# Two turns ahead of a tile's products, two scores ahead of the later queries, and a semaphore of its own for the first output weights

## The chip, the cores and the metric

The kernel runs on the eight cores of one Trainium2 chip. Each core does one half of one of four batches; the cores do not talk to each other. A core has five engines with an instruction stream each: TensorE (PE in the profile; its weight loads are PEld), VectorE (DVE), ScalarE (ACT), GpSimd (POOL) and SyncE (SP), which here only issues DMAs. ScalarE issues a few DMAs too (ACTq in the profile). The engines meet through semaphores: an instruction raises one when it is done, and another engine waits until it has reached a number. The metric is the time in microseconds of the slowest core.

## The reference

Four transformer blocks with 256 columns run one after the other over x (4 batches, 512 tokens). Each does adaptive layer norm, self-attention, adaptive layer norm, attention to a short context of 64 tokens, adaptive layer norm and a feed-forward. Cut to its core:

```python
# block 0 and, with other biases and gelu, block 2: 16 heads of 16 columns
h = ln(x) * (1 + sc1) + sh1
q, k, v = split(h @ Wqkv + bqkv)
x = x + attn(q, k, v) @ Wos + bos
h = ln(x) * (1 + sc2) + sh2
x = x + attn(h @ Wq + bq, context @ Wk + bk, context @ Wv + bv) @ Woc + boc
h = ln(x) * (1 + sc3) + sh3
x = x + gelu(h @ W1 + b1) @ W2 + b2
# block 1: 16 heads of 64 columns, rotary positions on queries and keys
x = attn(a, a, sa_wq, sa_wkv, sa_wo) + sa_bo + x          # a = adaln(x)
x = attn(a, ln(context), ca_wq, ca_wkv, ca_wo) + ca_bo + x
x = gelu(adaln(x) @ ff_w1 + ff_b1) @ ff_w2 + ff_b2 + x
# block 3: per-head layer norm of q and k, gated residuals, gated feed-forward
```

The scale and shift rows come from the condition vector, through `mods`, a matrix of 6400 rows that is multiplied and added up on the fly.

## The kernel before

**Stages.** `program` builds ten stages and lets each engine run its part of all ten in order: `setup`; `attend_self`, `attend_context_and_feed_forward` (block 0); `attend_wide`, `attend_wide_context_and_feed_forward` (block 1); `attend_self`, `attend_context_and_feed_forward` (block 2); `attend_own`, `attend_context`, `feed_forward_gated` (block 3). I call the context part of blocks 0 and 2 a narrow context (heads of 16 columns) and that of block 1 the wide context (64 columns). No planner sets the order: within a stage the order of each engine's instructions is the order in which the code writes them down, and semaphores hold the engines together.

**Tiles.** The 512 tokens are four tiles of 128. The layer norm gives rows in `work` (L381), TensorE turns a tile into PSUM (`pe_turn`, L406), and ScalarE scales and shifts it into `hT` (`act_modulate`, L416), where the next products read it. A stage begins with the turns and modulations of the stage before (`front`).

**Setup.** SP issues, in this order: cond, ctx, the vectors, the first rows of `mods`, x, `L0_Wqkv` (five DMAs), `L0_Wos` (two), two bias rows spread over all partitions (L214), the rest of the block's `mods`, and rotary tables. `Wqkv`, `Wos` and the two rows count on one semaphore, `weights_in`. In the first `attend_self` TensorE waits for all of it (`pe.wait_ge(*loaded)`) before the first products of queries and keys (L1028). The first scores are L813. VectorE adds a bias row to v (L1124), GpSimd adds the other to x (L337), and `Wos` is read at the end of the stage (L1082).

**Keeping the clock.** `keep_clock(bank, n)` (L159) issues n bf16 products of 128x512 that nobody reads; the code puts them where TensorE would idle.

**Narrow context.** Queries of tokens 0 to 255 and 256 to 511 are made in two halves (`project_queries`, L1576) and copied with their bias by ScalarE (L1641). There are eight steps, two for each tile. A step m is: score (TensorE, L1555), maximum, subtraction (VectorE, L1211, L1217), exp (ScalarE, L1198), sum, reciprocal (VectorE, L1221, L1223), division (GpSimd, L1235; the last on VectorE), turn (TensorE, L1193), copy (ScalarE, L1204), product with v (TensorE, L1562). Steps 0 to 3 read the first half's queries. TensorE's loop issues score j, turn j-3, product j-4 and, every second time, an output projection (L1568).

**Feed-forward.** TensorE makes 16 hidden pieces (`pe_up`, L1410; eight for each half of the tokens), ScalarE applies the function (L1424), and `pe_down(t)` (L1418) makes tile t of the output. The end of its order is: `pe_up` up to the last piece, `pe_down(2)`, turns of tiles 0 and 1 for the next stage, `pe_down(3)`. In block 2 the next stage's input is made in another way (`own`).

**Wide context.** Queries come in four groups p. For each, TensorE makes products (L2288), VectorE rotates them into four terms (`rotate`, L1919), GpSimd joins the terms (`join`, L1926, L1927), and four DMAs move the group into `stack` (`stack_queries`, L2234). ScalarE issues groups 0 and 2, SP groups 1 and 3, and after that SP issues the weights `down`. ScalarE then copies v from PSUM (L2413). TensorE waits for the keys' DMAs, for the rotation and for all v copies, and then runs its eight steps (scores L2325). Steps 0 and 1 read groups 0 and 1, step 2 needs groups 2 and 3.

## Time and profile before

| | |
|---|---|
| median of 3 runs | 694.01 us (693.61 to 710.57) |
| the profiled execution | 693.61 us |
| its span on the slowest core (core 2) | 691.8 us |
| spans of the eight cores | 686.4 to 691.8 us |
| busy on core 2: TensorE, VectorE, ScalarE, GpSimd | 634.4, 405.8, 300.1, 203.7 us |
| chain that ended last: TensorE, VectorE, ScalarE, DMA | 72%, 15%, 5%, 2% |

The time of a run lies 1.8 us over the span of its slowest core, since the span counts from the first to the last instruction. The profile is one execution. Its timeline gives, for each run of like instructions, the start, the length, and in brackets the time the engine was idle before it and who ended that. The chain of waits is followed back from the last instruction; the profile says in it what each step was released by.

### The profile page before, as it was taken

To read this page: it belongs to the slowest core of one execution; us is meant where nothing else is said; L and a number is where in the kernel's file an instruction comes from. 1 tells how busy PE (TensorE), PEld (TensorE's weight loads), DVE (VectorE), ACT (ScalarE), POOL (GpSimd) and SP (SyncE) were. 2 spreads that over 40 slices of the span, in tenths; PEclk is the share of its full clock that TensorE was granted. 3 is DMA by queue.
4 is the path that set the end of the run, shared out by engine and by line. 5 is a ranking of instruction groups with operands and counts; after the bars stand their busy time and mean duration, and the time that the engine had idled before them with its cause. 6 is when DMAs were issued, how large, how long until landed. Compare 5 with 4: busy or idle time off the path is not lost.

```text
span 691.8 us, 10699 instructions; the slowest of 8 cores (686.4 to 691.8 us)
## 1 busy us (share of the span) xinstructions
PE 634.4 (92%) x4142; PEld 399.0 (58%) x4142; DVE 405.8 (59%) x866; ACT 300.1 (43%) x647; POOL 203.7 (29%) x201
## 2 busy tenths in 40 slices
PE   4799998889999899999977899899999799999898
PEld 2344435468743566668837788544435378554467
DVE  5286645882482777762387453586644945773732
ACT  2246563462204766662103452355553463545331
POOL 4400002340284766662262233700002331100310
PEclk9899999999999999999998999999999999999999
DMA  6330003231099400000964024030004100100500
GB/s 152 95 92 1 1 1 108 83 123 69 0 128 138 153 1 3 1 1 27 245 131 95 1 66 147 2 102 1 1 1 127 53 1 1 38 2 1 183 0 16
DMA packets 32050, 41.37 MB, mean 60 GB/s; under 512 B 3520, under 2 KB 25344, under 8 KB 32000
## 3 DMA queue, kind: packets, MB, share of 16 engines
q1 hardware_dynamic: 31360, 39.64, 23.1%
q10 hardware_dynamic: 640, 1.05, 0.9%
q8 instruction: 33, 0.54, 0.3%
q14 instruction: 17, 0.14, 0.1%
HBM read 33.08 MB, written 0.26 MB: 48 GB/s over the span
## 4 chain that ended last, share of the span: by engine, by line
PE 72%; DVE 15%; ACT 5%; DMA 2%; issue 2%; SPq 2%; POOL 2%; DVEq 0%; ACTq 0%; POOLq 0%
PE ps L813 7%; PE ps L836 6%; PE ps L1410 6%; PE ps L1418 5%; PE ps L850 5%; PE ps L2048 4%; PE ps L2030 4%; PE ps L2023 4%; PE ps L2063 4%; DVE stack L898 3%; DVE work L1217 2%; PE ps L159 2%; PE ps L1459 2%; DVE small L1211 2%; PE ps L2055 2%
## 5 line engine op out<-in xcount | busy, mean ns | idle before, releaser
L898 DVE TENSOR_REDUCE stack<-ps 128x1 f32<-128x512 f32 x160 | 98.5, 682 | 30.8 <-PE ps L813 30.8
L398 POOL TENSOR_TENSOR small<-small,power 128x1 f32<-128x1 f32 x40 | 23.4, 586 | 309.3 <-DVE small L377 303.3
L942 ACT ACTIVATE work<-ps 128x512 f32<-128x512 f32 x160 | 82.3, 605 | 53.0 <-PE ps L836 53.0
L1999 POOL TENSOR_TENSOR work<-work,small 128x512 f32<-128x512 f32 x64 | 65.8, 1039 | 36.5 <-DVE small L2160 36.5
L813 PE MATMUL ps<-stack 32*128 32x512 f32 x320 | 72.0, 633 | 2.3 <-DVE stack L1139 2.1
L836 PE MATMUL ps<-stack 32*128 32x512 f32 (+1 forms) x384 | 59.7, 548 | 1.8 <-DVE stack L905 0.9
L416 ACT ACTIVATE hT<-ps,shift,scale 128x128 f32<-128x128 f32 x80 | 31.0, 455 | 60.7 <-PE ps L406 60.7
L2150 DVE TENSOR_REDUCE small<-ps 128x1 f32<-128x512 f32 x64 | 41.1, 684 | 20.7 <-PE ps L2023 20.4
L358 DVE TENSOR_TENSOR x<-ps,x 128x256 f32<-128x256 f32 x36 | 15.2, 423 | 64.8 <-PE ps L1418 34.7
L2104 ACT ACTIVATE work<-ps,small 128x512 f32<-128x512 f32 x64 | 43.4, 683 | 21.2 <-DVE small L2150 21.2
L813 PEld LDWEIGHTS ps<-stack 32*128 32x128 f32 x320 | 29.1, 183 | 28.1 <-DVE stack L898 13.4
L1418 PE MATMUL ps<-w,work 128*128 128x256 f32 x192 | 43.4, 381 | 1.8 <-ACT work L1424 1.8
L1410 PE MATMUL ps<-hT,w 128*128 128x256 f32 x192 | 43.6, 380 | 1.0 <-ACT hT L416 1.0
L159 PE MATMUL ps<-identb 128*128 128x512 bf16 x158 | 42.7, 389 | 0.0
L850 PE MATMUL ps<-work,values 128*32 128x512 f32 (+1 forms) x384 | 38.3, 526 | 2.9 <-ACT work L942 2.7
L1235 POOL TENSOR_TENSOR work<-work,small 128x512 f32<-128x512 f32 x24 | 25.0, 1042 | 52.6 <-DVE small L1223 52.6
L1418 PEld LDWEIGHTS ps<-w,work 128*128 128x128 f32 x192 | 35.9, 190 | 7.6 <-ACT work L1424 1.9
L1410 PEld LDWEIGHTS ps<-hT,w 128*128 128x128 f32 x192 | 35.8, 190 | 6.3 <-issue 1.7
L836 PEld LDWEIGHTS ps<-stack 32*128 32x128 f32 x384 | 27.4, 183 | 17.5 <-issue 5.6
L2030 PEld LDWEIGHTS ps<-ident,work 128*128 128x128 f32 x256 | 27.4, 140 | 17.5 <-issue 11.5
L2030 PE MATMUL ps<-ident,work 128*128 128x128 f32 x256 | 35.0, 279 | 2.3 <-DVE work L1978 2.3
L2023 PE MATMUL ps<-stack 64*128 64x512 f32 x128 | 35.9, 639 | 1.4 <-ACT work L2104 1.4
(211 smaller groups left out, 1099.9 us busy)
## 6 DMA issues: line engine op xcount, KB each, us to landing
stack<-work SPq DMA_DIRECT2D x16, 256.0 KB, 11.4
w<-in_L_w SPq DMA_DIRECT2D x3, 1024.0 KB
stack<-in_mods SPq DMA_DIRECT2D x1, 2304.0 KB, 15.3
stack<-in_mods SPq DMA_DIRECT2D x2, 1024.0 KB, 12.8
w<-in_L_W SPq DMA_DIRECT2D x2, 1024.0 KB, 8.3
w<-in_L_ff_w SPq DMA_DIRECT2D x2, 1024.0 KB, 7.7
w<-in_L_W_fc SPq DMA_DIRECT2D x2, 1024.0 KB, 8.2
rows<-in_rows SPq DMA_DIRECT2D x12, 128.0 KB, 8.5
```

The costliest lines, as they stand in the source:

```text
L159: self.nc.tensor.matmul(self.ps[:, bank, :], self.identb, self.identb.unsqueeze(1).broadcast_to([P, 4, P]), start=True, stop=True)
L813: matmul(bank, self.q[rows, g, i * P:(i + 1) * P], self.keys[rows, g, :], start=True, stop=True, tile_position=(32 * a, 0)).then_inc(self. ...
L836: last = matmul(bank[:, n * self.queries:(n + 1) * self.queries], self.keys[rows, g, tile * P:(tile + 1) * P], self.q_less_max[rows, g % 2 ...
L850: last = matmul(ring.at(("weighed", g))[32 * a:32 * a + 32, 0:self.queries], self.v[:, tile, n, :], self.probs[:, n % 8, tile, 0:self.quer ...
L898: vector.tensor_reduce(self.less_max[:, g % 2, i, at:at + 1], ring.at(("score", s, a)), axis=AX.X, op=ALU.max, negate=True).then_inc(self. ...
L942: k.nc.scalar.activation(self.probs[:, n % 8, i * per:(i + 1) * per, 0:self.queries], src, ACT.Exp, scale=NARROW ** -0.5).then_inc(self.ex ...
L1410: last = k.nc.tensor.matmul(k.ps[:, self.up_banks[n % 4], 0:OWN], k.weight(self.up)[:, c, m * P:(m + 1) * P], k.hT[:, c, half * OWN:(half ...
L1418: last = k.nc.tensor.matmul(self.bank(t), self.hidden[:, m, t * P:(t + 1) * P], k.weight(self.down)[:, m, :], start=m == 0, stop=m == FC - 1)
L1999: nc.gpsimd.tensor_tensor(probs[:, m % SLOTS, :], probs[:, m % SLOTS, :], inverse[:, m:m + 1].broadcast_to([P, T]), ALU.mult).then_inc(div ...
L2023: matmul(k.ps[:, (2 * n + r) % 4, :], q_st[half, slot, i * P:(i + 1) * P], k_st[half, slot, :], start=True, stop=True).then_inc(scores.sem, 1)
L2030: last = nc.tensor.transpose(k.ps[:, 4 + m % 2, i * P:(i + 1) * P], probs[:, m % SLOTS, i * P:(i + 1) * P], k.ident)
L2104: nc.scalar.activation(probs[:, m % SLOTS, :], k.ps[:, m % 4, :], ACT.Exp, bias=less_max[:, m % 4:m % 4 + 1], accum_out=sums[:, m:m + 1]). ...
```

## The change

1. In `setup`, the rows and `L0_Wos` get the semaphore `first_rows_and_output_weights_in`; the rows are issued before `Wos`. TensorE waits for it at the end of the first `attend_self`, VectorE before the v bias, GpSimd before the bias of x. `keep_clock` in `setup` issues 9 and 4 products instead of 6 and 2.
2. In the narrow contexts scores 0 and 1 are issued before the second half's queries, and ScalarE's exps 0 and 1 before that half's copies. The four clock products before the second half go, and three at step 2 become two at step 3.
3. In the feed-forwards of blocks 0 and 1 the turns of tiles 0 and 1 stand before `pe_down(2)`.
4. In the wide context SP issues groups 1 and 2, ScalarE groups 0 and 3, the latter behind the v copies. The second join of group 3 is made by VectorE. TensorE waits for the v copies at step 4 only, and there are clock products before the steps (6), at step 2 (4) and at step 3 (3).

```diff
@@ -464,6 +464,8 @@
     ahead = k.ahead(ahead)
+    first_in = k.semaphore("first_rows_and_output_weights_in")
+    first_rows = [k.rows[:, 2 * ((k.stage + 1) % 2) + n, :] for n in range(2)]
 
@@ -489,6 +491,10 @@
         k.load_ahead(sp, ahead)
+        for n, name in enumerate(("L0_bv_self", "L0_bos")):
+            r = ROWS.index(name)
+            sp.dma_start(first_rows[n], ins["rows"][r:r + 1, :].broadcast_to([P, D])).then_inc(first_in.sem, 16)
+        k.load(sp, "L0_Wos", first_in)
         rest.sp_load(sp)
@@ -532,10 +538,10 @@
         pe.wait_ge(*copied.at(1))
-        k.keep_clock(3, 6)
+        k.keep_clock(3, 9)
         for t in range(2):
             tail.pe_turn(pe, t)
-        k.keep_clock(3, 2)
+        k.keep_clock(3, 4)
 
@@ -980,14 +986,15 @@
 
-def attend_self(k, front, ahead, context, w, bias_at, w_out, norm, mods, first=0):
+def attend_self(k, front, ahead, context, w, bias_at, w_out, norm, mods, first=0, with_weights=True):
 
...
     moved = [None, *(k.semaphore(f"keys_moved_{g}") for g in range(1, GROUPS))]
-    heads, tail = SelfNarrow(k, context, T, moved, first), Tail(k, norm, front, bias=True, banks=(0, 1, 2, 3))
+    rows_in = k.loaded() if with_weights else k.semaphore("first_rows_and_output_weights_in").at(64)
+    heads, tail = SelfNarrow(k, context, T, moved, first), Tail(k, norm, front, bias=True, banks=(0, 1, 2, 3), row_in=rows_in)
     ahead, loaded, v_bias = k.ahead(ahead), k.loaded(), k.row(0)
@@ -1073,6 +1080,7 @@
         heads.pe(pe, beside)
+        pe.wait_ge(*rows_in)
         pe.wait_ge(*back_in.at(1))
@@ -1132,7 +1140,7 @@
 
-        dve.wait_ge(*loaded)
+        dve.wait_ge(*rows_in)
         take_values(0)
@@ -1144,6 +1152,8 @@
         s.passed(n)
+    if not with_weights:
+        k.semaphore("first_rows_and_output_weights_in").passed(64)
     mods.passed()
@@ -1550,7 +1560,8 @@
             i, u = divmod(m, 2)
-            pe.wait_ge(*q_ready.at(2 * (1 + i // 2)))
+            if m >= 2:
+                pe.wait_ge(*q_ready.at(2 * (1 + i // 2)))
             heads.pe_bank_free(pe, m)
@@ -1569,7 +1580,8 @@
         def project_queries(half):
-            k.keep_clock(6 + half, 4)
+            if half == 0:
+                k.keep_clock(6, 4)
             pe.wait_ge(*front.modulated.at(2 * C * (half + 1)))
@@ -1583,12 +1595,15 @@
         front.pe_turn(pe, 3)
+        pe.wait_ge(*q_ready.at(2))
+        score(0)
+        score(1)
         project_queries(1)
         for j in range(steps + 5):
-            if j == 2:
-                k.keep_clock(6, 3)
-            if j < steps:
+            if 2 <= j < steps:
                 score(j)
+            if j == 3:
+                k.keep_clock(6, 2)
             if 3 <= j < steps + 3:
@@ -1615,13 +1630,13 @@
             pe.wait_ge(*own.row_in.at(3))
+        if not own:
+            after.pe_turn(pe, 0)
+            after.pe_turn(pe, 1)
         ffn.pe_down(pe, 2)
...
             own.pe_turn(pe, 1)
-        else:
-            after.pe_turn(pe, 0)
-            after.pe_turn(pe, 1)
         ffn.pe_down(pe, 3)
@@ -1636,6 +1651,9 @@
             front.act_modulate(act, 2 * half + 1)
+            if half == 1:
+                heads.act_exps(act, 0)
+                heads.act_exps(act, 1)
             act.wait_ge(*product.at(half + 1))
@@ -1645,7 +1663,7 @@
         for j in range(steps + 5):
-            if j < steps:
+            if 2 <= j < steps:
                 heads.act_exps(act, j)
@@ -2189,7 +2207,7 @@
         "product", "k_product", "rotated", "k_rotated", "joined", "k_joined", "v_product", "v_ready", "cleared", "rotary_loaded")
-    k_in, o_in = k.semaphores("k_in_0", "o_in")
+    k_in, o_in, joined_last = k.semaphores("k_in_0", "o_in", "joined_last")
     q_in = [k.semaphore(f"group_in_{g}") for g in range(GROUPS)]
@@ -2227,7 +2245,9 @@
     def stack_queries(engine, p):
-        engine.wait_ge(*joined.at(2 * p + 2))
+        engine.wait_ge(*joined.at(2 * p + 2 if p < 3 else 7))
+        if p == 3:
+            engine.wait_ge(*joined_last.at(1))
         for r in range(2):
@@ -2249,7 +2269,7 @@
                 sp.dma_start(k_st[at:at + 32, :, :, r * M:(r + 1) * M].rearrange("p i g t -> p (i g) t"), k_both[r * 64:(r + 1) * 64, a, :, :]).then_inc(k_in.sem, 16)
-        for p in (1, 3):
+        for p in (1, 2):
             stack_queries(sp, p)
@@ -2262,7 +2282,10 @@
             pool.wait_ge(*turned.at(4 * p + 4))
-            join(k, lambda i: terms[:, p % 2, i, :], lambda a: q_both[:, p, a, :], joined)
+            if p < 3:
+                join(k, lambda i: terms[:, p % 2, i, :], lambda a: q_both[:, p, a, :], joined)
+            else:
+                nc.gpsimd.tensor_tensor(q_both[:, p, 0, :], terms[:, p % 2, 0, :], terms[:, p % 2, 1, :], ALU.subtract).then_inc(joined.sem, 1)
         tail.pool_bias(pool)
@@ -2343,10 +2366,14 @@
 
+        pe.wait_ge(*turned.at(4 * GROUPS))
+        k.keep_clock(0, 6)
         pe.wait_ge(*k_in.at(64))
-        pe.wait_ge(*turned.at(4 * GROUPS))
-        pe.wait_ge(*v_ready.at(4))
         for j in range(steps + 6):
+            if j in (2, 3):
+                k.keep_clock(j, 4 if j == 2 else 3)
+            if j == 4:
+                pe.wait_ge(*v_ready.at(4))
             if j < steps:
@@ -2371,9 +2398,9 @@
             ffn.pe_up(pe, n)
-        ffn.pe_down(pe, 2)
         after.pe_turn(pe, 0)
         after.pe_turn(pe, 1)
+        ffn.pe_down(pe, 2)
         ffn.pe_down(pe, 3)
@@ -2393,6 +2420,8 @@
                 turn_keys()
+        dve.wait_ge(*turned.at(4 * GROUPS))
+        nc.vector.tensor_tensor(q_both[:, 3, 1, :], terms[:, 1, 2, :], terms[:, 1, 3, :], ALU.add).then_inc(joined_last.sem, 1)
         tail.dve_coefficients(dve)
@@ -2403,14 +2432,14 @@
             front.act_modulate(act, t)
-        for p in (0, 2):
-            stack_queries(act, p)
+        stack_queries(act, 0)
         act.wait_ge(*cleared.at(2))
...
                 nc.scalar.activation(v[half, 4 * u:4 * u + 4, a, :], src, ACT.Copy).then_inc(v_ready.sem, 1)
+        stack_queries(act, 3)
 
@@ -2436,7 +2465,7 @@
             ffn.act_up(act, n)
-    for s, c in ((product, GROUPS), (k_product, 1), (turned, 4 * GROUPS), (k_turned, 4), (joined, 2 * GROUPS), (k_joined, 2), (v_product, 2), (v_ready, 4),
+    for s, c in ((product, GROUPS), (k_product, 1), (turned, 4 * GROUPS), (k_turned, 4), (joined, 2 * GROUPS - 1), (joined_last, 1), (k_joined, 2), (v_product, 2), (v_ready, 4),
                  (cleared, 2), (rotary_in, 32), (k_in, 64), (o_in, steps), (k.late_in, 48)):
@@ -2469,10 +2498,10 @@
             return MOD_AT["L3"] + C * i
-        start = setup(k, norm0(0), ["L0_Wqkv", "L0_Wos", (0, "L0_bv_self"), (1, "L0_bos")])
+        start = setup(k, norm0(0), ["L0_Wqkv"])
 
         context = Context(k, ["L0_Wk", "L0_Wv"], None, "L0_Wk", "L0_Wv", ("L0_bk", 0), "L0_bv")
-        self0 = attend_self(k, start.tail, ["L0_Wq", "L0_Woc", (1, "L0_boc")], context, "L0_Wqkv", 0, "L0_Wos", norm0(1), rest_of_mods(k))
+        self0 = attend_self(k, start.tail, ["L0_Wq", "L0_Woc", (1, "L0_boc")], context, "L0_Wqkv", 0, "L0_Wos", norm0(1), rest_of_mods(k), with_weights=False)
         context0 = attend_context_and_feed_forward(k, self0.tail, ["L1_sa_wq", "L1_sa_wk", "L1_sa_wv", (1, "L1_sa_bo")], context, "L0_Wq", ("L0_bq", 0), "L0_Woc", norm0(2),
```

## Rows read from the trace of the kernel before

**Rows 1.** The page: busy time of each engine, share, instructions.
```profile
PE 634.4 (92%) x4142; PEld 399.0 (58%) x4142; DVE 405.8 (59%) x866; ACT 300.1 (43%) x647; POOL 203.7 (29%) x201
```

**Rows 2.** View of all cores.
```profile
core 2: 691.8 us, clock 0.990
...
core 6: 686.4 us, clock 0.993
```

**Rows 3.** Chain of waits, core 2, setup: start us, length us, what.
```profile
10.69 8.90 DMA rows<-in_rows
...
19.64 3.65 PE ps L1028 x32
...
27.30 2.01 PE ps L1028 x32
```

**Rows 4.** Timeline, core 2, setup: start, us, engine, line, operation, [idle].
```profile
11.39 2.74 PE L159 MATMUL ps<-identb 128*128 128x512 bf16 x6
...
15.50 1.51 ACT L416 ACTIVATE hT<-ps,shift,scale 128x128 f32<-128x128 f32 x4 [3.32 <-PE ps L406]
...
30.29 1.14 PE L813 MATMUL ps<-stack 32*128 32x512 f32 x8 [1.03 <-DVE stack L1139]
```

**Rows 5.** Timeline of TensorE, core 6, the same stretch.
```profile
16.91 2.42 PE L1028 MATMUL ps<-hT,w 128*32 128x256 f32 x32 [0.25 <-ACT hT L416]
...
25.59 1.14 PE L813 MATMUL ps<-stack 32*128 32x512 f32 x8 [1.02 <-DVE stack L1139]
```

**Rows 6.** Windows, core 2: width, busy (count) by engine, PEclk, DMA, GB/s.
```profile
2.00:14.00 12.00, 6.44 (x90) 4.22 (x90) 6.03 (x25) 1.14 (x4) 4.92 (x6) 1.00 0.74 193
```

**Rows 7.** Timeline, core 2, the first narrow context's start.
```profile
117.07 0.84 ACT L1641 ACTIVATE work<-ps,vec 128x256 f32<-128x256 f32 x2 [2.08 <-PE ps L1576]
...
118.51 1.03 PE L159 MATMUL ps<-identb 128*128 128x512 bf16 x4
...
119.71 1.99 PE L1576 MATMUL ps<-hT,w 128*128 128x256 f32 x8 [0.17 <-ACT hT L416]
...
121.54 1.88 PE L1555 MATMUL ps<-stack,work 128*128 128x512 f32 x4
...
122.60 0.69 DVE L1211 TENSOR_REDUCE small<-ps 128x8 f32<-128x512 f32 x1 [3.06 <-PE ps L1555]
```

**Rows 8.** Timeline, core 2, the second narrow context's start.
```profile
531.72 1.03 PE L159 MATMUL ps<-identb 128*128 128x512 bf16 x4
...
535.81 0.69 DVE L1211 TENSOR_REDUCE small<-ps 128x8 f32<-128x512 f32 x1 [4.28 <-PE ps L1555]
```

**Rows 9.** Windows, core 2, the first narrow context's steps.
```profile
124.00:140.00 16.00, 12.00 (x75) 5.91 (x74) 14.88 (x30) 7.80 (x15) 6.55 (x7) 1.00 0.14 49
```

**Rows 10.** Timeline, core 2, the end of the first two feed-forwards.
```profile
165.03 0.41 DVE L381 TENSOR_SCALAR work<-x,small 128x256 f32<-128x256 f32 x1 [0.66 <-POOL small L398]
...
168.71 3.72 PE L1418 MATMUL ps<-w,work 128*128 128x256 f32 x16 [0.56 <-ACT work L1424]
...
172.27 0.60 PE L406 MATMUL ps<-ident,work 128*128 128x128 f32 x4
...
428.00 3.72 PE L1418 MATMUL ps<-w,work 128*128 128x256 f32 x16 [0.57 <-ACT work L1424]
```

**Rows 11.** Timeline, core 2, the wide context.
```profile
361.47 1.59 ACT L2413 ACTIVATE values<-ps 64x256 f32<-64x256 f32 x4 [18.20 <-issue]
...
364.23 0.60 SPq L187 DMA_DIRECT2D w<-in_L_ff_w  x1
```

**Rows 12.** Chain of waits, core 2, the wide context.
```profile
363.43 5.70 DMA stack<-work
```

**Rows 13.** Windows, core 2, the wide context.
```profile
364.00:368.00 4.00, 2.64 (x15) 2.44 (x13) 2.58 (x4) 0.63 (x1) 0.00 (x0) 0.74 1.08 170
```

**Rows 14.** Timeline of TensorE, core 1, wide context: scores 0 to 3.
```profile
361.73 3.75 PE L2325 MATMUL ps<-stack 128*128 128x128 f32 x16 [3.60 <-issue]
...
366.71 3.75 PE L2325 MATMUL ps<-stack 128*128 128x128 f32 x16 [1.22 <-DMA stack<-work]
```

## The prediction, as written before the change was run

> **What bounds the kernel now.** I read the page first, then the view of all cores, then the chain of waits and the timeline stage by stage. TensorE is busy for 92% of the span [rows 1], but that share is an average. What an edit is worth depends on which wait ends last in its own stage. The slowest core needs 691.8 us and the fastest 686.4 [rows 2], and I wanted to know where they part.
>
> They part in setup. On core 2 the chain goes through a DMA of 8.90 us into `rows`, and the first products of queries and keys start only at 19.64 [rows 3]. ScalarE had tiles 0 and 1 of hT ready at 15.50 + 1.51 = 17.01 [rows 4]. So 2.6 us is a wait for bytes that these products do not read: the semaphore also counts `Wos` and two bias rows. The idle time has a second price. The 32 products then take 3.65 us, and the same 32 take 2.01 us when they run again at 27.30 [rows 3]: TensorE was at 1.2 GHz instead of 2.4. Core 6, where the rows came in time, starts these products at 16.91 after 0.25 us of waiting for ScalarE, needs 2.42 us for them, and reaches its first L813 at 25.59 [rows 5]; core 2 reaches it at 30.29 [rows 4]. From there to the end core 6 needs 686.4 - 25.59 = 660.8 us and core 2 691.8 - 30.29 = 661.5 us. Nearly all the spread between the cores is this stretch.
>
> In the narrow contexts VectorE sets the pace: 14.88 of 16 us busy, TensorE 12.00 [rows 9]. Its first step begins when score 0 is there, at 122.60 [rows 7]. The wide context waits twice: once for v copies that stand behind DMA issues on ScalarE's queue (they start at 361.47 [rows 11]), then for the last queries, whose last DMA takes 5.70 us from 363.43 [rows 12].
>
> **Setup.** `Wos` and the two rows get a semaphore of their own; the rows are now issued ahead of `Wos`, and both still stand in SP's queue behind `Wqkv` and ahead of the modulation weights, so nothing behind them moves. Is `Wqkv` in by 17.01? Everything up to it is 2.1 MB by the sizes of its issues (cond, ctx, vectors, first modulations, x, `Wqkv`), and by 14 us 12 us x 193 GB/s = 2.3 MB had been moved [rows 6]. From the other side: if its last piece, issued at about 7.8, took the rows' 8.90 us [rows 3], it would land at 16.7. I take the start from ScalarE. Then core 6's time from start to L813 holds, 25.59 - 16.91 = 8.68, less 2.42 - 2.01 = 0.41 if the clock is up: 8.27. Five more clock matmuls cover idle time. Six took 2.74 us, so nine may end at 11.39 + 4.11 = 15.50 and push the first turn by up to 0.5 us; they cost nothing at full clock. I take 0.3. Core 2: 17.01 + 0.05 + 0.3 + 8.27 = 25.6, a gain of **4.7** (bounds 2 and 5.5). Core 6 gains 0.4. VectorE's `take_values` and GpSimd's bias now wait for the new semaphore at about 19.6 at worst; the first v product is not there before 17.4 + 2.0 + 0.6 = 20.0, so the wait hides, and TensorE's own wait for it stands 80 us later.
>
> **Narrow contexts, twice.** Scores 0 and 1 move in front of the second half's queries, and four clock matmuls there go. They read the first half's queries (ready at 117.07 + 0.84 = 117.91) and can start where those clock matmuls did, at 118.51 [rows 7]. Score 0 takes 122.60 - 121.54 = 1.06 us to reach VectorE, so the first maximum starts at 119.57 instead of 122.60: 3.03 earlier. The eight query products (119.71 to 121.54, 1.83 us) now run behind score 1 at about 120.2 to 122.1; score 2 follows and arrives at 123.1, just as VectorE finishes its first 3.5 us of work. I take 0.1 off. On ScalarE the second half's queries now stand behind two exps and are ready at about 124; score 4, the first to read them, is issued some 4 us later. From 531.72 to 535.81 is the same 4.09 us as in the first context [rows 7, 8], so the gain is the same: 2 x 2.9 = **5.8** (bounds 4.5 and 6.1). VectorE stays the bound, so nothing takes this back.
>
> **Turns ahead of tile 2's products, twice.** TensorE idles 0.56 and 0.57 us in front of `pe_down(2)`, waiting for the last hidden activation, and the turns of tiles 0 and 1 (0.60 us with the last one's drain) come 3.6 us later [rows 10]. Tile 1's rows are ready at 165.03 + 0.41 = 165.4, 2.7 us before TensorE gets there, so the turns fit into the idle time. What is saved is their issue time, between 0.4 and 0.6: 2 x 0.45 = **0.9**. The third feed-forward has other code there and keeps its order.
>
> **Wide context.** ScalarE no longer issues group 2; it copies v at once and then issues group 3. SP issues groups 1 and 2 and then `down`, which was issued at 364.23 [rows 11] and now goes about 2.5 us earlier. GpSimd loses one join of the last group to VectorE. That makes group 3 ready at most 0.5 us earlier, and VectorE has slack there. So scores 0 and 1 start 1 to 2 us earlier, but score 2 needs group 3. The DMA engines are full, share 1.08 at 170 GB/s [rows 13], with 1.5 MB of groups 1 to 3, so issuing 0.5 us earlier gains little. On core 1 score 2 starts 366.71 - 361.73 = 4.98 us after score 0 [rows 14], on core 2 about 6.0. Bounds on its landing: -1.0 (core 2's late piece goes) and +1.5 (an equal share to `down` while 0.25 MB is left, at 170 GB/s). I take +0.5. Three clock matmuls ahead of score 3 cost up to 1.4 us at half clock; scores 0 to 3 ran at half clock on core 1 (3.75 us for 16 matmuls each time), but VectorE needs 2.1 us there anyway: +0.3. That is +0.8 on most cores and about 0 on core 2, whose late piece made it 1 us worse than they are.
>
> A rule speaks against this part. In the Trainium skill, DMA: Bandwidth & Descriptors, section Queues, rings and completion order, each DMA engine takes turns between its queues packet by packet, and a completion count lands only after every earlier write of that engine. By it `down` would hold up group 3's count, as in the first rival; no row here has the two side by side.
>
> **Sum.** Core 2: 4.7 + 5.8 + 0.9 + 0 = 11.4, span 680.4. Core 6: 686.4 - 0.4 - 5.8 - 0.9 + 0.8 = 680.1. The cores come together, which is why I trust the sum for the slowest. The profiled execution took 693.61 us, 1.8 over its span, so 682.2; the median of the runs is 0.4 above it: **682.6 us**.
>
> **Rivals.**
> - *`down` delays group 3 in full.* It is 1 MB in the other queue, landing while 0.5 MB is left. An equal share gives +3 us instead of +0.5: 685. For it: full DMA engines [rows 13]. Against: its 1 KB pieces come from HBM and pass quickly. 16%.
> - *Setup stays bound by DMA.* `Wqkv` is cut into 512-byte pieces and one slow engine may end at 18.5. Then +1.5 for the wait and +1.6 for a clock down again [rows 3]: 685.7. Against: the 16.7 above. 13%.
> - *Slower: the clock falls in the narrow contexts' steps.* Of 11 clock matmuls around the queries and first steps 5 go. If TensorE stayed at 1.2 GHz, its 12.00 us of 16 [rows 9] would grow by 3.65 / 2.01 = 1.8 to 21.8, past VectorE: +6 to 10 us per context, 682.6 + 16 = 698. It decides from 16 / 12.00 = 1.33 times TensorE's work. Against: the removed ones stand where real work now goes, and the granted clock is 1.00 there. 4%.
> - *Scores ahead bring less than they say*, because the steps wait for something else than VectorE: half of 5.8, 685.5. 5%.
> - *More than forecast*: group 3 lands early, all clocks up: 680.2. 10%, of which a part is past 2%.
>
> **The numbers.** The forecast, 681 to 684.5, has 52%. The range reaches over the rivals at 685 to 686 with some slack for the slowest of eight cores: 680.0 to 687.5. Faster by over 2% means below 680.1; 2% is about what a measurement can tell from no change. Faster 0.10, within 0.86, slower 0.04.
>
> **What would show it.** Right: the first products start near 17 on all cores, take about 2.0 us, and L813 follows at 25 to 26 everywhere; VectorE's first maximum comes 4.1 - 3.0 = 1.1 us after where the clock matmuls stood; no 0.6 us idle in front of `pe_down(2)`; in the wide context score 0 starts earlier and score 2 waits for a DMA for 4 us or more. Wrong: a DMA releases the first products; score 2 lands later than 5.5 us after the old place of score 0; VectorE idles between the steps.

## Result, and the profile after

The changed kernel takes **686.96 us** (median of 4 runs, 686.36 to 687.02) against 693.81 for the kernel before on the same chip: a ratio of 0.9899, 95% interval 0.9888 to 0.9911. It is 6.85 us faster, a difference that is measured but lies within 2%. The forecast was 682.6 us with a gain of 11.4; the range of 680.0 to 687.5 holds the time, near its upper end, while the narrower 681 to 684.5 does not. The question of this section is therefore where the other 4.4 us went. In some executions the cores of one or both halves of the chip are granted less clock and the kernel takes some per cent longer, so ratios compare like executions alone, and no time is given for the first four runs, on a chip where nearly all were of this kind (717.56 us for the kernel before), and for one kernel with half of them.

The view of all cores of the changed kernel: span and mean granted TensorE clock.

```profile
core 0: 683.7 us, clock 0.995
core 1: 683.0 us, clock 0.992
core 2: 684.3 us, clock 0.992
core 3: 684.5 us, clock 0.990
core 4: 683.2 us, clock 0.993
core 5: 684.5 us, clock 0.993
core 6: 683.9 us, clock 0.992
core 7: 684.0 us, clock 0.993
```

The cores have come together: 1.5 us between the fastest and the slowest, where there were 5.4 [rows 2]. So core 2, which the forecast worked on, is a fair core to follow. I set the starts of the same TensorE instruction in both traces side by side and watched how the difference grows:

| place on core 2 | before | after | gain so far | of this stretch | forecast |
|---|---|---|---|---|---|
| first scores (L813, now L819) | 30.29 | 26.32 | 3.97 | 3.97 | 4.7 |
| first turn of probabilities, narrow context 1 (now L1203) | 127.34 | 120.32 | 7.02 | 3.04 | 2.9 |
| next stage's first product after the first feed-forward (now L2081) | 176.16 | 168.71 | 7.45 | 0.43 | 0.45 |
| first value product of the wide context (L2314, now L2337) | 355.58 | 348.12 | 7.46 | 0.01 | 0 |
| first up product behind it (L1410, now L1420) | 405.84 | 401.70 | 4.14 | **-3.32** | 0 |
| turns ahead, second feed-forward | | | 4.58 | 0.44 | 0.45 |
| second narrow context | | | 7.62 | 3.04 | 2.9 |

The narrow contexts and the turns came out nearly to the tenth, setup gave 0.7 less, and the wide context gives back almost half of the 7.4 us won ahead of it.

**Setup.** The timeline of core 2 after (start us, length us, engine, line, operation, count, idle time before it and its releaser):

```profile
8.96 4.02 PE L159 MATMUL ps<-identb 128*128 128x512 bf16 x9
...
15.12 1.34 PE L406 MATMUL ps<-ident,work 128*128 128x128 f32 x4 [2.14 <-DVE work L585]
15.91 1.50 ACT L416 ACTIVATE hT<-ps,shift,scale 128x128 f32<-128x128 f32 x4 [6.15 <-PE ps L406]
...
16.25 1.91 PE L159 MATMUL ps<-identb 128*128 128x512 bf16 x4
...
18.09 1.98 PE L1035 MATMUL ps<-hT,w 128*32 128x256 f32 x32
...
21.81 0.87 DVE L1132 TENSOR_TENSOR values<-ps,rows 128x256 f32<-128x256 f32 x2 [4.23 <-DMA w<-in_L_Wos]
...
26.32 1.14 PE L819 MATMUL ps<-stack 32*128 32x512 f32 x8 [1.03 <-DVE stack L1147]
```

No DMA releases the first products any more (before: an 8.90 us transfer of `rows` [rows 3]), and they take 1.98 us instead of 3.65. But they start at 18.09 instead of 17.36. ScalarE is done at 17.41, 0.4 later than in the profiled execution of before [rows 4], and the four clock matmuls end at 18.16. TensorE runs slow over this whole stretch: the nine take 4.02 us, 0.45 each, and the four behind the idle time 1.91, 0.48 each, where four take 1.03 in the narrow context below. So the four stand on the path for about 0.7, where I had allowed 0.3. The output weights came later than forecast too: VectorE waits for them until 21.81, where the forecast had both in by 19.6 at worst. On this core that is not on the chain of waits; on the seven others VectorE's first values, at 20.06 to 21.89, are released by TensorE. The windows of this core don't show the slow clock (width, busy time and count of PE, PEld, DVE, ACT, POOL, then PEclk, DMA share, GB/s):

```profile
15.00:18.00 3.00, 2.88 (x8) 1.16 (x8) 2.10 (x12) 2.07 (x5) 1.20 (x3) 1.00 0.71 193
```

The granted clock stands at 1.00, while the durations are those of the low level. At the start of the program it is the durations that have to be read.

What sets this stretch now is the chain of waits of core 2 after, in its first long pieces (start us, length us, what):

```profile
2.43 7.38 DMA stack<-in_mods
18.16 1.91 PE ps L1035 x32
23.33 2.01 PE ps L1035 x32
```

The landing of the first modulations has taken the place of `rows`. Over the eight cores its piece on the chain lasts 6.52 to 7.52 us, the first products start between 16.73 and 18.09 and take 1.97 to 3.26 us, and the first scores start between 25.11 and 26.95. Core 2's 1.98 us is therefore one of the best: the forecast's "about 2.0" holds on three cores of eight.

**The narrow contexts.** Timeline of core 2 after, first narrow context:

```profile
112.88 1.03 PE L159 MATMUL ps<-identb 128*128 128x512 bf16 x4
...
114.52 1.88 PE L1566 MATMUL ps<-stack,work 128*128 128x512 f32 x4
115.58 0.69 DVE L1221 TENSOR_REDUCE small<-ps 128x8 f32<-128x512 f32 x1
116.24 1.89 PE L1588 MATMUL ps<-hT,w 128*128 128x256 f32 x8
116.91 0.68 DVE L1221 TENSOR_REDUCE small<-ps 128x8 f32<-128x512 f32 x1
...
117.96 1.88 PE L1566 MATMUL ps<-stack,work 128*128 128x512 f32 x4
```

Scores 0 and 1 start at 114.52, and VectorE's first maximum follows 1.06 later, as it did before [rows 7]. The second half's queries run at 116.24, under VectorE's first step, and take nothing from it. The stretch of steps, as windows with the same columns:

```profile
116.50:132.50 16.00, 13.51 (x82) 7.35 (x80) 14.88 (x29) 8.04 (x16) 6.25 (x6) 1.00 0.41 96
```

VectorE is busy 14.88 of 16 us as before [rows 9], and the granted clock is 1.00 with five of the eleven clock matmuls gone.

**The turns.** Timeline of core 2 after, end of the first feed-forward:

```profile
160.97 0.60 PE L406 MATMUL ps<-ident,work 128*128 128x128 f32 x4
...
161.70 7.17 PE L1428 MATMUL ps<-w,work 128*128 128x256 f32 x32
```

They fill the idle time that stood in front of the third down product [rows 10], and the last two down products run as one block.

**The wide context.** Timeline of core 2 after:

```profile
348.93 5.06 SPq L2254 DMA_DIRECT2D stack<-work  x8
...
353.38 2.53 ACTq L2254 DMA_DIRECT2D stack<-work  x4
354.04 0.81 SPq L187 DMA_DIRECT2D w<-in_L_ff_w  x1
354.41 2.02 PE L2348 MATMUL ps<-stack 128*128 128x128 f32 x16 [0.78 <-DMA stack<-work]
...
356.27 1.03 PE L159 MATMUL ps<-identb 128*128 128x512 bf16 x4
...
363.94 2.05 PE L2348 MATMUL ps<-stack 128*128 128x128 f32 x8 [6.65 <-DMA stack<-work]
365.78 1.49 PE L159 MATMUL ps<-identb 128*128 128x512 bf16 x3
...
367.06 1.91 PE L2348 MATMUL ps<-stack 128*128 128x128 f32 x8
```

And its chain of waits:

```profile
355.28 8.57 DMA stack<-work
363.94 2.05 PE ps L2348 x8
```

Scores 0 and 1 do start earlier. Then TensorE waits 6.65 us for group 3, whose last DMA takes 8.57 us where it took 5.70 [rows 12]. In between stands the thing that the forecast's first rival named: `down`, issued on SyncE's queue at 354.04, while group 3 goes out on ScalarE's from 353.38. The second loss is at 365.78: three clock matmuls at the low clock between score 2 and score 3. Windows of core 2 after:

```profile
356.00:360.00 4.00, 1.29 (x8) 0.55 (x7) 3.04 (x6) 1.26 (x2) 0.78 (x1) 0.94 0.94 211
360.00:364.00 4.00, 0.06 (x1) 0.09 (x1) 0.00 (x0) 0.00 (x0) 0.27 (x1) 0.50 0.80 188
364.00:368.00 4.00, 4.00 (x16) 3.30 (x17) 1.94 (x3) 0.52 (x1) 0.00 (x0) 0.50 0.00 0
```

From 360 to 364 almost nothing computes, and the clock is at 0.50, TensorE's 1.2 GHz, when score 2 can begin. By these marks the landing is 2.2 us later than the shifted one of before (363.43 + 5.70 - 7.46 = 361.67, now 363.85), and the other 1.1 lies behind the start of score 2, where the clock matmuls and the low clock are. Core 2 was the one core whose group 3 had come late before. Counted from the first value product, group 3 landed 12.54 to 12.68 us later on the seven others (13.55 on core 2), and 15.65 to 16.18 after the change, so on those seven the landing itself is 3.1 to 3.6 us later.

### The profile page after: what moved, and what is told of

It reads as the page before. It is cut to its first block, busy times and chain, and to the rows that moved or that the text cites. A ratio compares the mean times of both kernels' runs of the same rounds, so it can differ in the third digit from the quotient of the medians.

```text
span 684.5 us, 10716 instructions; the slowest of 8 cores (683.0 to 684.5 us)
## 1 busy us (share of the span) xinstructions
PE 633.0 (92%) x4150; PEld 398.0 (58%) x4150; DVE 407.6 (60%) x867; ACT 299.5 (44%) x647; POOL 203.1 (30%) x200
## 4 chain that ended last, share of the span: by engine, by line
PE 71%; DVE 16%; ACT 5%; DMA 2%; issue 2%; POOL 2%; ACTq 0%; SPq 0%; DVEq 0%; POOLq 0%
PE ps L819 7%; PE ps L842 6%; PE ps L1420 6%; PE ps L1428 5%; PE ps L856 5%; PE ps L2066 4%; PE ps L2048 4%; PE ps L2041 4%; PE ps L2081 4%; DVE stack L904 3%; DVE work L1227 2%; DVE small L1221 2%; PE ps L1469 2%; PE ps L2073 2%; PE ps L2366 2%
## 5 line engine op out<-in xcount | busy, mean ns | idle before, releaser
L819 PE MATMUL ps<-stack 32*128 32x512 f32 x320 | 72.0, 633 | 2.3 <-DVE stack L1147 2.1
L159 PE MATMUL ps<-identb 128*128 128x512 bf16 x166 | 46.2, 400 | 0.0
L819 PEld LDWEIGHTS ps<-stack 32*128 32x128 f32 x320 | 29.1, 183 | 28.2 <-DVE stack L904 13.4
L1420 PE MATMUL ps<-hT,w 128*128 128x256 f32 x192 | 43.6, 380 | 1.0 <-ACT hT L416 1.0
L1420 PEld LDWEIGHTS ps<-hT,w 128*128 128x128 f32 x192 | 35.8, 190 | 6.2 <-issue 1.7
```

The costliest lines, as they stand in the source:

```text
L159: self.nc.tensor.matmul(self.ps[:, bank, :], self.identb, self.identb.unsqueeze(1).broadcast_to([P, 4, P]), start=True, stop=True)
L819: matmul(bank, self.q[rows, g, i * P:(i + 1) * P], self.keys[rows, g, :], start=True, stop=True, tile_position=(32 * a, 0)).then_inc(self. ...
L1420: last = k.nc.tensor.matmul(k.ps[:, self.up_banks[n % 4], 0:OWN], k.weight(self.up)[:, c, m * P:(m + 1) * P], k.hT[:, c, half * OWN:(half ...
```

## Experiments

**How they are read.** Two measures, both from the traces, resolve more than the total time. *The stretch* is the time from the first value product of the wide context (L2314 before; the expectations call it the time from the last self product) to the first up product behind it (L1410 before), per core, the median of eight. *The rest* is a core's span less the start of its first scores, so it leaves the scatter of setup out. Before: stretch 49.6 us, rest 659.9 to 661.5, mostly 660.8. After: stretch 53.4, rest 657.2 to 658.2. Where the table has a dash for the time, the ratio and the stretch are used; scores 0 and 1 take 2.02 us there too. The six runs that leave the change's wide context as it is have stretches of 53.0 to 53.6, and that scatter is what a difference has to be held against. All ratios are against the kernel before on the same chip.

| run | us | ratio (95%) | stretch | rest |
|---|---|---|---|---|
| change | 686.96 | 0.9899 (0.9888-0.9911) | 53.4 | 657.2-658.2 |
| change again | 686.80 | 0.9895 (0.9879-0.9910) | 53.6 | 657.1-658.2 |
| `down` after group 3 | - | 0.9868 (0.9848-0.9888) | 49.6 | - |
| group 3 on SyncE | - | 0.9862 (0.9842-0.9883) | 49.7 | - |
| no clock matmuls, wide | - | 0.9897 (0.9883-0.9911) | 52.8 | - |
| wide context undone | 683.11 | 0.9841 (0.9827-0.9855) | 49.1 | 652.9-654.6 |
| setup undone | 690.34 | 0.9957 (0.9944-0.9969) | 53.5 | 657.2-658.2 |
| narrow contexts undone | - | 0.9991 (0.9980-1.0001) | 53.6 | 662.8-664.6 |
| turns undone | 688.23 | 0.9914 (0.9901-0.9927) | 53.6 | 658.1-659.2 |
| setup clock 6 and 2 | 687.10 | 0.9900 (0.9886-0.9914) | 53.0 | 657.2-657.7 |
| mended, setup 9 and 2 | 682.95 | 0.9845 (0.9832-0.9859) | 50.0 | 653.1-654.6 |
| mended, setup 9 and 4 | 683.34 | 0.9844 (0.9830-0.9858) | 49.6 | 653.2-654.7 |

**1. `down` held back until group 3 is there.**

```diff
         for p in (1, 2):
             stack_queries(sp, p)
+        sp.wait_ge(*q_in[3].at(64))
         k.load(sp, down, ffn.weights_in)
```

> The changed kernel, but in the wide context's step SyncE issues the load of `down` only after the last group of stacked queries (group 3, issued by ScalarE) has landed. Theory A (`down` is under way in SyncE's queue while group 3 moves in ScalarE's, and the two share the DMA engines): the landing of group 3, 8.57 us after its work on core 2 in the changed kernel, falls to 5 to 6 us, score 2 starts 2 to 3 us sooner, and the kernel takes 684 to 685 us, 2 to 3 us less than the change's 687. Rival B (group 3 is late because it is issued last, from ScalarE, behind the values' copies and groups 0 to 2, whatever `down` does): no change, 687. Rival C (`down` is then late for its own user, the feed-forward's down products): a wait appears there and eats the gain.

Chain of waits of this run, core 2:

```profile
381.02 5.42 DMA stack<-work
386.53 2.04 PE ps L2349 x8
```

The landing falls from 8.57 to 5.42 us with nothing else changed: the order of the work up to 381.02 is the change's. On cores 3 and 7 it falls from 8.82 and 8.69 to 5.32 and 5.29. Windows of this run, core 2, over the whole landing and over 4 us of it, about 1 us behind the work:

```profile
381.02:386.44 5.42, 2.03 (x15) 1.29 (x13) 3.47 (x6) 1.26 (x2) 1.57 (x2) 0.88 0.83 119
382.00:386.00 4.00, 1.05 (x6) 0.31 (x4) 2.80 (x6) 1.26 (x2) 1.02 (x1) 0.90 0.86 123
```

And windows of the changed kernel, core 2, over its whole landing and over its fastest part:

```profile
355.28:363.85 8.57, 2.01 (x15) 1.27 (x13) 3.47 (x6) 1.26 (x2) 1.56 (x2) 0.75 0.91 199
358.80:361.20 2.40, 0.00 (x0) 0.00 (x0) 0.31 (x2) 0.18 (x1) 1.04 (x1) 0.66 1.11 368
```

Without `down` 5.42 us x 119 GB/s = 0.65 MB move until group 3 is in, with it 8.57 x 199 = 1.71 MB. The difference, 1.06 MB, is all of `down` (1024 KB), and it is the same on every core: 1.68 to 1.71 MB against 0.62 to 0.66. In the 4 us from 356 it is 0.35 MB more (211 and 123 GB/s), at nearly the same busy share (0.94 and 0.86). So the engines are not slower beside `down`; they move its bytes too, and group 3 is counted in only when all of them have passed. Theory A holds. Rival C doesn't: `down` is issued at 386.45, 6.7 us after its place in the queue, and from the first up product to the first down product it is 9.35 us in the change and 9.34 here.

**2. Group 3 on SyncE's queue, in front of `down`.**

```diff
-        for p in (1, 2):
+        for p in (1, 2, 3):
             stack_queries(sp, p)
...
-        stack_queries(act, 3)
```

> The changed kernel with group 3 of the stacked queries issued by SyncE, in front of `down` in the same queue, instead of by ScalarE. Theory A (`down` shares the DMA engines with group 3 only when it stands in the other queue): the landing falls to 5 to 6 us after the work as in the kernel before, 684 to 685 us. Rival B (the earlier halves of the join and the number of transfers in flight make it late, not the queue): 687. If this run gains and the one with `down` held back gains as much, the cause is the order of `down` against group 3; if only that one gains, it is something that lies behind group 3 in either queue.

Chain of waits, core 2:

```profile
380.86 5.00 DMA stack<-work
```

5.00 us, and on the cores 3 and 7 5.47 and 4.86. So no wait is needed; that `down` stands behind group 3 in the same queue is enough. Timeline of the same core:

```profile
373.84 7.61 SPq L2254 DMA_DIRECT2D stack<-work  x12
...
385.95 1.73 PE L2348 MATMUL ps<-stack 128*128 128x128 f32 x8 [3.78 <-DMA stack<-work]
```

`down` is issued at 381.50, right behind the twelfth piece and 4.4 us before score 2 starts, so it can be under way for most of the landing. That it is, the bytes say: 0.79 to 0.85 MB move in the landing on seven cores (1.07 on core 3), where it was 0.62 to 0.66 with `down` held back. What counts is not whether it has been issued, but that its bytes stand behind the queries' bytes. The two ways give the same stretch, 49.7 and 49.6, though they differ in when `down` may start.

**3. Without the clock matmuls ahead of scores 2 and 3.**

```diff
-            if j in (2, 3):
-                k.keep_clock(j, 4 if j == 2 else 3)
```

> The changed kernel without the seven clock matmuls in front of scores 2 and 3 of the wide context. The theory is that these stand on the path: after the wait for group 3 the three ahead of score 3 run at the low clock (1.49 us on core 2, 1.28 of it on the chain), so without them the kernel takes about 1.1 us less, 686. Rival: they hold the granted clock up, and without them the products of the heads run slow for longer: 0 to 2 us more, 687 to 689.

The stretch is 52.8, where the versions with these clock matmuls have 53.0 to 53.6: 0.2 to 0.8 us, with its sign as expected but less than its size, and not far from the scatter; the ratio alone can't tell it from none. The rival is out, since the stretch does not get longer. The landing stays at 8.64 us here, so this and the cause above are separate. Where the queries come in time the matmuls buy nothing either: in the two mended versions below, both without them, the stretch is 50.0 and 49.6, with them 49.7.

**4. The whole edit of the wide context undone.** It ran twice. The first run gave a ratio of 0.9856 (0.9826-0.9885) and a stretch of 49.6; the table has the second.

> The changed kernel with the whole edit of the wide context undone (both halves of the last join on GpSimd, group 3 on SyncE's queue behind group 1, `down` behind it, the wait for the values ahead of all steps, no clock matmuls). By the comparison of the two traces the wide context costs 3.3 us on core 2 and 3.9 on a typical core: expected 683.3 to 684, that is 3 to 4 us less than the change. If the rest of the change merely moved the wait there (the wide context would have stood later whatever its order): 687.

> Again the changed kernel with the whole edit of the wide context undone, now for a time that stands beside 682.95 us, the version with group 3 on SyncE in front of `down`. Its profile gave 49.5 us from the last self product to the first up product, the other version 49.9 (the change 53.3 to 53.6, the kernel before 49.5). Theory: the edit of the wide context buys nothing even where `down` keeps out of its way: expected 683.0, ratio 0.985, within 0.6 us of the other version. Rival: the earlier scores 0 and 1 and the split join are worth the 0.5 to 1 us that the forecast gave them: 683.5 to 684.

683.11 us, and its ratio lies wholly under the change's: taking this part back is a gain of 3.7 us. Chain of waits, core 2, second run, on which group 3 came late as on core 2 before:

```profile
356.10 5.59 DMA stack<-work
361.78 2.06 PE ps L2343 x8
```

Here everything is as in the kernel before, 5.59 against 5.70 [rows 12]. The theory holds, and more plainly than it was put: the earlier scores 0 and 1, the split join and the earlier copies of the values bring nothing measurable even where `down` is out of the way, since score 2 waits for group 3 in every version (stretch 49.1 and 49.6 undone, 49.6 to 50.0 mended).

**5. The other three parts, each undone.**

> The changed kernel with the setup as before: output weights and the two rows of the first self-attention loaded by that kernel's order, ahead lists as before, clock matmuls 6 and 2. By the comparison of the traces the setup edit gave 3.97 us on core 2 and, since every core's end is set by the slowest, about 3.3 to 4 us of the kernel's time: expected 690.3 to 691 us on an undisturbed chip, a ratio 0.005 to 0.006 above the change's. If the cores' ends don't follow the starts of their first scores: no more than 1 us.

690.34 against 686.80: 3.5 us, as expected. The rest is 657.2 to 658.2, the same as the change's, so all of it lies ahead of the first scores. Their starts are 26.32 to 31.87 here, with 23.46 to 27.88 in the change on the same chip; the slowest core sets the time, 31.87 - 27.88 = 4.0.

> The changed kernel with the two narrow contexts as before (no scores ahead of the second half's queries). The traces show 3.04 us for each of the two contexts on core 2, so 6.1 us more than the change: a ratio 0.009 above it, 0.999 of the kernel before. If the gain of the narrow contexts were partly the earlier setup that is carried through: 3 us or less.

The ratio goes from 0.9895 to 0.9991, 0.0096 x 693.6 = 6.7 us, and the rest from about 657.8 to 663.9, 6.1 us. Its profiled execution took 693.15 us. The narrow contexts' gain is their own.

> The changed kernel with the turns 0 and 1 behind the third down product again in the three feed-forwards that had them moved. By the traces each of the two that lie ahead of another block gives 0.43 to 0.44 us: 0.9 us more than the change's 686.8, ratio 0.9908. Rival: the turns are covered anyway, no change.

The edit moves them back in two feed-forwards, not three; the third never had them moved. Ratio 0.9914, so 1.3 us by it, with an uncertainty as large as the effect. The rest, 658.1 to 659.2 against 657.1 to 658.2, hardly overlaps the change's and is about 1.0 longer: the turns do bring their microsecond.

**6. The clock matmuls in setup.**

```diff
-        k.keep_clock(3, 9)
+        k.keep_clock(3, 6)
...
-        k.keep_clock(3, 4)
+        k.keep_clock(3, 2)
```

> The changed kernel with six and two clock matmuls in the setup instead of nine and four. Where the clock is low the four take 1.91 us and end 0.5 to 0.9 us behind ScalarE's last modulation; without them the first products start sooner but run at the low clock (3.5 to 3.65 us instead of 1.97 to 2.6). Theory A (the two cancel): within 0.5 us of the change, 686.3 to 687.3. Theory B (the four are a loss): 686.0 or less. Theory C (the clock they hold is worth more than they cost): 687.5 or more.

687.10, theory A. Timeline of core 2 of this run:

```profile
14.32 1.50 ACT L416 ACTIVATE hT<-ps,shift,scale 128x128 f32<-128x128 f32 x4 [4.14 <-PE ps L406]
14.66 1.06 PE L159 MATMUL ps<-identb 128*128 128x512 bf16 x2
15.96 3.65 PE L1035 MATMUL ps<-hT,w 128*32 128x256 f32 x32 [0.24 <-ACT hT L416]
```

Two clock matmuls end ahead of ScalarE, and the products start 0.14 us behind it but take 3.65 us; behind four they start some 0.7 late and take 1.98 on core 2 of the change. From ScalarE's end to the first scores that is 10.18 us here and 8.91 there. Over the eight cores it is 9.0 to 10.2 here, and 8.4 to 9.7 and 8.4 to 10.1 in the two runs of the change, so four tend to be better. Yet the time doesn't show it, since a core's start differs from run to run by more than that.

**7. A version that beats both.** The change with edits 2 and 3, and once with two and once with four clock matmuls in setup.

> A version that should beat both: the change, with group 3 of the stacked queries issued by SyncE in front of `down`, without the clock matmuls ahead of scores 2 and 3, and with two instead of four clock matmuls behind the setup's first two turns. Expected against the change: 3.8 us in the wide context (the stretch from the last self product to the first up product: 53.3 in the changed kernel, 49.7 with group 3 on SyncE), another 0.5 for the clock matmuls in the wide context, and in the setup up to 0.9 us where the four run cold (1.91 us) past ScalarE's last modulation, on the chain of the first products: 682 to 683 us on an undisturbed chip, a ratio of 0.983 to 0.985. If the two fewer clock matmuls leave TensorE's granted clock low at the first products, the setup loses what it gains: 0.985.

> The version that took 682.95 us (group 3 on SyncE in front of `down`, no clock matmuls ahead of scores 2 and 3), with the change's own setup, four clock matmuls instead of two behind its first turns. If the four cost what they give: 682.5 to 683.4. If they were a loss of their 0.85 us: 683.8.

682.95 and 683.34 us, 1.55% below the kernel before and 3.5 to 3.9 us below the change. The slowest and the fastest core of the first:

```profile
...
core 3: 681.5 us, clock 0.997
...
core 7: 677.9 us, clock 0.997
```

Chain of waits, core 2, of the first: 

```profile
357.53 4.75 DMA stack<-work
```

The rest is 653.1 to 654.6. The two setups can't be told apart. Nor can these versions be told from the change with its wide context undone; they are three ways to the same 683 us, and the last is the simplest.

## Why the prediction was right, and where not

**Setup: the mechanism right, 0.7 us less than forecast on core 2.** On all eight cores the first products start 0.15 to 0.8 us behind ScalarE's last modulation and no DMA releases them, so "I take the start from ScalarE" held and `Wqkv` was in; the rival in which setup stays bound by DMA is out for `Wqkv`. From the start of the products to the first scores it took 26.32 - 18.09 = 8.23 us on core 2, for 8.27 taken from core 6. That it met the term so well is in part luck: the term supposes a clock that is up, and on the other cores it took 8.2 to 9.5. What failed is the term for the clock matmuls, "they cost nothing at full clock. I take 0.3": TensorE ran slow, they stood on the path for 0.7, and ScalarE itself was 0.4 later. Why TensorE was still slow, no run shows: on core 2 2.14 us of idle time lay between the nine and the turns, but on core 0 only 0.45, and the turns took 1.34 us on both. The chain shows why ScalarE's time moves: behind `rows` stood another transfer, the first modulations, whose landing is scattered (5.71 to 7.91 us on the cores of the second run of the change that have it on their chain). The forecast took core 2's ScalarE time of one execution as fixed.

**Narrow contexts: right.** 3.04 each for 2.9. The 0.1 taken off for score 2 wasn't needed. The clock stayed at 1.00, so the rival on the other side, in which it falls, is out.

**Turns: right.** 0.43 and 0.44 for 0.45, and the experiment agrees with the 0.9.

**Wide context: wrong, and nearly the whole miss.** The sum had 0 on core 2 and +0.8 on the others; measured are 3.3 on core 2 and 3.8 to 4.0 by the median stretch. The step that failed is the landing of group 3: "Bounds on its landing: -1.0 and +1.5 (an equal share to `down` while 0.25 MB is left). I take +0.5." Against the landing of before it came 3.1 to 3.6 us later on seven cores and 2.2 on core 2, outside these bounds. Experiment 1 gives the price of `down` on core 2: 8.57 us beside it, 5.42 without it, so **+3.2**, and experiment 2 agrees with 5.00. Held back, `down` leaves the landing where it was before, 12.5 to 12.8 us behind the first value product. The error lies in the bytes: I let `down` take an equal share only while the last quarter of a megabyte of queries was left, but its whole 1 MB passed before group 3 was counted in. The forecast's own sign of being wrong came true with it: score 2 was to start no later than 5.5 us after the old place of score 0, and starts 363.94 - (363.27 - 7.46) = 8.1 us after it. The rival that was given 16%, "`down` delays group 3 in full", had +3 and 685; its size was right, and the argument against it ("its 1 KB pieces come from HBM and pass quickly") led astray: they do pass quickly, at 368 GB/s for 2.4 us, but all of them pass first. Clock matmuls were the second term, +0.3; without them the stretch is 0.2 to 0.8 us shorter, so that term may have been right.

The rule that the forecast had set against itself fits what was measured. In the Trainium skill, DMA: Bandwidth & Descriptors, section Queues, rings and completion order, each DMA engine takes turns between its queues, and a count comes only after every earlier write of that engine. The trace agrees: in one queue, behind group 3, `down` cost nothing though it was issued 4.4 us before score 2 started; in the other queue it cost 3.2 us. No run here tells the turns from the late count.

**The sum.** 3.97 + 3.04 + 0.43 - 3.32 + 0.44 + 3.04 = 7.60 on core 2, whose span fell by 7.5; the forecast had 4.7 + 2.9 + 0.45 + 0 + 0.45 + 2.9 = 11.4. Of the 3.8 between them 3.3 are the wide context and 0.7 setup, less 0.3 that the narrow contexts gave more. With the wide context mended, the rest comes to 653.1 to 654.6, and the forecast's was 680.4 less 25.6 = 654.8: what remains above 682.6 is the start of the slowest core. The range holds the time only because it was drawn to reach over the rivals at 685 to 686; the sum itself was 4.4 us off.

## What to carry to other kernels

Before a transfer that nobody waits for yet is moved forward, look which transfer is waited for while it will be moving, and whether both stand in one queue; put the urgent one ahead of it in the same queue, and cost an overlap across queues by all the bytes that pass until the urgent count lands. A score that starts early is worth nothing if the next one waits for the same late data as before. Where clock matmuls end a pause, compare their time at the low clock with what the following products lose by it.

## What the runs showed of the hardware that was not expected

- Two queues sharing the DMA engines: the busy share is about the same with and without `down` (0.94 and 0.86), only the bytes differ (211 and 123 GB/s). On core 2 the share is 1.11 while 368 GB/s pass, and it was 1.08 at 170 GB/s [rows 13]. A full share therefore didn't say how much more would pass, and the forecast had read it as a full engine.
- Nine clock matmuls at the start of the program did not bring TensorE up on core 2: they took 4.02 us, the four turns 2.14 us after them 1.34 (0.94 in the narrow context) and the four clock matmuls 1.91 (1.03 there). On core 1 the nine took 3.80, and 0.89 us after them the four took 1.03. The granted clock of core 2 reads 1.00 over all of it, and on core 2 also over the 3.65 us of the first products with six and two clock matmuls, a duration that the kernel before had at 0.50 (its window from 19.6 to 23.3).
- The same program's first scores start between 23.46 and 27.88 us on the cores of one run. In this kernel the slowest of eight such starts is what a setup edit is paid in.
